# One-hot matrices of a graph kernel: four per VectorE instruction, compared against a row held in PSUM

## The diff under test

VectorE makes the one-hots of a whole group by one `tensor_tensor` of up to 128x512 elements, both operands broadcast: the row 0..127, read from PSUM bank 1, into which it is copied at the start of each layer, and the column of destinations from `rdcol`. The instruction for the next group is issued after the second visit of a group, behind the accumulation of the visit before the group. `hot_made` counts groups, and TensorE waits for it before the first visit of a group only.

```diff
@@ TensorE, visits
                             for u in range(b0, b0 + n):
                                 gv = (g * 2 + q) * HG + u
-                                pe.wait_ge(s["hot_made"], gv + 1)
+                                if u == b0:
+                                    pe.wait_ge(s["hot_made"], (g * 2 + q) * NBT + bi + 1)
                                 pe.wait_ge(s["weighted"], gv + 1)
@@ VectorE, layer_start
                         dve.sem_inc(s["dve_paused"], 1)
+                        v.tensor_copy(banks[1][:, 0:P], iota_row[:, :])
                         v.memset(nodes[:, :, :], 0.0).then_inc(s["nodes_cleared"], 1)
@@ VectorE, visits
-                        def one_hot(u):
-
-                            v.tensor_scalar(hot[:, u % 8, :], iota_row[:, :],
-                                            rdcol[:, bass.ds(first + q * HG + u, 1)], None, ALU.is_equal)\
-                                .then_inc(s["hot_made"], 1)
-                        for u in range(LEAD):
-                            one_hot(u)
+                        def one_hots(bi):
+
+                            b0, n = BATCH[bi]
+                            v.tensor_tensor(hot[:, b0 % 8:b0 % 8 + n, :], banks[1][:, 0:P].unsqueeze(1).broadcast_to([P, n, P]),
+                                            rdcol[:, bass.ds(first + q * HG + b0, n)].unsqueeze(2).broadcast_to([P, n, P]),
+                                            ALU.is_equal).then_inc(s["hot_made"], 1)
+                        one_hots(0)
                         for bi, (b0, n) in enumerate(BATCH):
                             for u in range(b0, b0 + n):
-                                if u + LEAD < HG:
-                                    one_hot(u + LEAD)
                                 if u >= 2:
                                     accumulate(u - 2)
+                                if u == b0 + 1 and bi + 1 < NBT:
+                                    one_hots(bi + 1)
```

## The computation

```python
h = h_in @ Wl
a = (h @ asl)[src_f] + (h @ adl)[dst_f] + ea_f @ (Wel @ ael)
a = jnp.where(a > 0, a, 0.2 * a)
m = jax.ops.segment_max(a, dst_f, num_segments=n)
ea = jnp.exp(a - m[dst_f])
denom = jax.ops.segment_sum(ea, dst_f, num_segments=n)
alpha = ea / denom[dst_f]
out = jax.ops.segment_sum(h[src_f] * alpha[:, None], dst_f, num_segments=n) + bl
mu = jnp.mean(out, axis=-1, keepdims=True)
var = jnp.var(out, axis=-1, keepdims=True)
out = (out - mu) * jax.lax.rsqrt(var + 1e-05) * gl + bel     # x 3 layers; result: layernorm(x + out)
```

## Where the time went without the edit

| | us |
|---|---|
| median of 3 runs (lowest, highest) | 6473.78 (6460.05, 6486.06) |
| profiled execution, its own time | 6482.78 |
| its span | 6481.0 |
| TensorE matmul busy | 4197.5 (65%) |
| VectorE busy | 3577.5 (55%) |
| ScalarE busy | 1924.7 (30%) |
| GpSimd busy | 4578.4 (71%) |
| of that, 4783 gathers (L541), mean 950 ns | 4545.4 |
| 4836 one-hots (L1326), mean 305 ns | 1379.3 |
| 4836 accumulations (L1321), mean 295 ns | 1425.1 |
| matmuls of visits (L742), idle before them put down to the one-hots | 254.4 |

### One profiled run, no edit

One profiled execution on the slowest core, in us unless ns is written; L12 is line 12 of the kernel. 1 busy time (PEld: TensorE's weight loads), 2 busy tenths in 40 slices (PEclk: granted clock), 3 DMA queues, 4 the chain that ended last, 5 costly groups with the idle time before them and its releaser, 6 DMA issues.

```text
span 6481.0 us, 165241 instructions
## 1 busy us (share of the span) xinstructions
PE 4197.5 (65%) x20857; PEld 3585.4 (55%) x20858; DVE 3577.5 (55%) x13807; ACT 1924.7 (30%) x6115; POOL 4578.4 (71%) x4824
## 2 busy tenths in 40 slices
PE   7788778888886535656655556653666655556655
PEld 7777777777775424444444444543444444444444
DVE  4455554555556735555555555573555555555557
ACT  2333443344433312222222222221222222222224
POOL 5677777777777277777777777727777777777772
PEclk6566675666655655555555555565555555555555
DMA  7444444444443122222223222212222223222232
GB/s 203 125 132 133 138 145 127 132 135 135 133 126 101 55 80 82 81 81 81 81 81 90 86 81 81 82 54 80 81 81 81 81 81 89 87 81 81 81 88 59
DMA packets 301567, 633.97 MB, mean 98 GB/s; under 512 B 124785, under 2 KB 175633, under 8 KB 300977
## 3 DMA queue, kind: packets, MB, share of 16 engines
q0 software_dynamic: 154064, 315.68, 18.5%
q1 hardware_dynamic: 85609, 201.68, 9.2%
q10 hardware_dynamic: 61304, 111.49, 5.4%
HBM read 604.92 MB, written 23.54 MB: 97 GB/s over the span
## 4 chain that ended last, share of the span: by engine, by line
POOL 44%; PE 27%; issue 19%; DVE 6%; ACT 1%; DMA 1%; DVEq 1%; ACTq 0%; POOLq 0%; SPq 0%
POOL ring L541 44%; PE bank L742 11%; PE bank L621 7%; PE bank L630 5%; PE bank L685 2%; ACT ring L982 1%; DVE hot L1326 1%; DVE nodes L1082 1%; DVE nodes L1321 0%; DVE stats L1090 0%; DMA tnat<-tcol 0%; DVEq L1321 0%; DVE hbuf L1135 0%; DVE ring L1292 0%; DVE bmax L1271 0%
## 5 line engine op out<-in xcount | busy, mean ns | idle before, releaser
L541 POOL DMA_INDIRECT ring<-table,ixs x4783 | 4545.4, 950 | 1756.1 <-issue 1666.6
L742 PE MATMUL bank<-ring,hot 128*128 (+1 forms) x9672 | 2632.9, 440 | 514.6 <-DVE hot L1326 254.4
L742 PEld LDWEIGHTS bank<-ring,hot 128*128 128x128 f32 x9672 | 2154.6, 313 | 745.8 <-issue 710.7
L1321 DVE TENSOR_TENSOR nodes<-nodes,bank 128x134 f32 x4836 | 1425.1, 295 | 1379.6 <-PE bank L742 965.8
L982 ACT ACTIVATE ring<-ring,wcol (+1 forms) x4836 | 1452.7, 388 | 149.7 <-DVE ring L1292 136.9
L1326 DVE TENSOR_SCALAR hot<-iota_row,rdcol 128x128 f32<-128x128 f32 x4836 | 1379.3, 305 | 68.8 <-issue 34.6
L970 ACT ACTIVATE wrow<-diff 62x128 f32<-62x128 f32 x81 | 25.0, 309 | 3335.3 <-DVE diff L1280 3279.3
L685 PE MATMUL bank<-dsplit,hot_t 128*128 x4836 | 683.1, 183 | 329.9 <-issue 84.8
L685 PEld LDWEIGHTS bank<-dsplit,hot_t 128*128 128x128 bf16 x4836 | 531.3, 118 | 604.8 <-issue 529.0
L697 PE MATMUL bank<-ident,scol 128*62 128x128 f32 (+1 forms) x81 | 31.8, 393 | 908.8 <-DVE scol L1239 908.8
L621 PEld LDWEIGHTS bank<-vcol,eat 128*128 128x128 f32 (+1 forms) x3136 | 593.0, 281 | 6.2 <-issue 5.7
(11 more groups left out here) (201 smaller groups left out, 1462.1 us busy)
## 6 DMA issues: line engine op xcount, KB each, us to landing
rdall<-rdrows SPq DMA_DIRECT2D x158, 992.0 KB
ring<-table SPq DMA_DIRECT2D x6400, 0.5 KB
ea<-in_edge_attr ACTq DMA_DIRECT2D x197, 512.0 KB
ring<-table,ixs POOLq DMA_INDIRECT x4783
traw<-tnat SPq DMA_DIRECT2D x1488, 1.5 KB
table<-hbuf SPq DMA_DIRECT2D x36, 256.0 KB, 2.3
strow<-struct SPq DMA_DIRECT2D x80, 77.5 KB
tirow<-tirows SPq DMA_DIRECT2D x54, 93.0 KB
```

The costliest lines, as they stand in the source:

```text
L541: p.indirect_dma_start(ring[:, h * G + k, 0:ROW], None, table, bass.IndirectOffsetOnAxis(ixs[:, h, k:k + 1], 0))\
L742: t.matmul(visit_sum(u), hot[:, u % 8, :], ring[:, bass.ds(h * G + q * HG + u, 1), :], start=True, stop=True)\
L1321: v.tensor_tensor(own, own, visit_sum(u), ALU.add)\
```

## A guess before measuring

Bounds taken: GpSimd's gathers in most of layers 1 and 2, TensorE in the edge stage, VectorE and TensorE at layers' ends. 6474 + 30 (+16 halves, +14 ends) = 6504, called 6500 us, range 6468 to 6530.

## Measured

Faster: a run takes 0.87% less time than it did.

The changed kernel is faster: median 6411.56 us (6406.6 to 6422.31, 6 runs) against 6466.91 us (6450.73 to 6505.73, 6 runs); ratio 0.9913, 95% interval [0.9885, 0.9941]. Its profiled execution has a span of 6409.8 us, 71.2 us less than that of before. The medians lie 55 us apart: the profiled execution of the kernel before lay above its median (6482.78 us, at a granted clock of 0.546), so some 16 of the 71 us between the two profiles are scatter.

A forecast was written before the change was run, and what follows sets the result against it.

The forecast's parts named there:

- most of layers 1 and 2 should not move: From 2350 to 3900 us GpSimd's gathers alone bound, one every 1.25 us; the change touches nothing there, so no gain.
- the waits taken out give nothing: Within an edge-stage group, one-hots stand a group ahead and TensorE's eight pieces run without a gap: three waits fewer gain nothing.
- The later start of a half: Each half begins with a whole group instead of one one-hot, 0.37 us later; 44 halves bound by TensorE: +16 us.
- At the layers' ends: After the last gathers, VectorE and TensorE set the pace: 3 x 3 halves of 2.3 us, partly hidden: +14 us.
- The strongest way to the other side: VectorE's shorter busy time frees picks and accumulations, 0.3 us for some 70 layer-end groups, half delays hidden: 6440 us; chance 0.07.

## Afterwards

### Why the prediction was wrong

The forecast was 6500 us, slower by half a per cent; measured were 6411.56 us, 0.9% faster. In short: the stage with edge items, the first 22 superblocks of layer 0, was forecast 16 us slower through later starts of its halves and got 75.5 us faster in the profiles, because TensorE's groups of four visits are shorter at 2.4 GHz and more of them run at it. Point by point:

- **The change touches nothing that GpSimd's gathers wait for, so most of layers 1 and 2 should not move.** The waits were read rightly, the durations were taken as fixed. A gather fell from 950 to 947 ns, 15.6 us over 4,783 of them. The merged instruction pays only with the compared row in PSUM: with the row in SBUF a gather took 967 ns and the kernel 6484.50 us. The first 23 superblocks of layers 1 and 2 went from 1763.7 and 1764.6 us to 1758.3 and 1758.4; SyncE's fetches, now level with the gathers in the chain, may cap the rest.
- **Within a group of the stage with edge items TensorE's pieces run without a gap, so the waits taken out give nothing, and each half only begins 0.37 us later: +16 us.** This is the step that failed. It holds for groups at 1.2 GHz, which take 4.53 us in every kernel. At 2.4 GHz the groups took 3.39 us, with gaps at the picks, the small matmuls for the next superblock, each of which there starts only behind the register instructions before it. In the three kernels whose TensorE stream has 1,108 or 2,340 instructions at the visits that only wait, such a group takes 3.34 to 3.39 us; in the six that have at most 30, 3.15 to 3.21, and putting one wait per group into the kernel before was enough for it. And the time at 2.4 GHz in this stage was taken as fixed: it went from 403 to 589 us, the granted clock from 1000 to 1900 us from 0.59 to 0.67. Halves at the lower clock take about 33 us, the others 24 to 29.
- **The main cause** of the measured outcome is therefore the stage with edge items. Its 22 superblocks took 1765.7 us and now take 1690.2, 76.8 us each on average, close to the 76.5 us that a superblock takes in the layers where the gathers set the pace; GpSimd waits 18.3 us for a free half of `ring`, the buffer of gathered rows, instead of 71.8. Of the 75.5 us some 16 are given back in the superblocks behind, up to the last half of the layer: they catch up with gathers made ahead, and now there is less to catch up with (232.8 us instead of 216.5). Putting one wait per group into the kernel before, and nothing else, took the ring's wait to 21.0 us and the kernel to 6438.61 us, about half of the gain; the remaining 27 us against the changed kernel are mostly the gathers, 4550.3 us there and 4529.8 in the changed kernel. The 53.5 us of the ring's wait are those of the two profiles, 71 us apart; between the medians, 55 us apart, it will have been less.
- **The later start of a half.** It is there: from the last visit of a half to the first of the next within a superblock TensorE's gap went from 3.3 to 3.9 us to 3.8 to 4.5 us, some 0.5 us where 0.37 was forecast. But once the gathers set the pace it is hidden: with the halves' early start put back the changed kernel took 6404.01 us, which the scatter does not tell from 6411.56.
- **At the layers' ends the merged instruction delays each half by 2.3 us, partly hidden: +14 us.** The mechanism was right and the size off. The merged instruction took 667 ns (estimate 0.65 us) and spreads two accumulations to 0.82 us as forecast. But between the two copies of weights in the last superblock of each layer, which is one half, 30.0, 30.1 and 30.1 us became 30.6, 30.8 and 30.8: 0.6 to 0.7 us. VectorE had been idle there before, waiting for TensorE's sums: 15.8 us between 2070 and 2330 us.
- **The strongest way to the other side** was named as freed picks and accumulations, 6440 us. The direction was right, with a chance of 0.07, and the picks did close up, but not because VectorE was less busy: with VectorE unchanged and one wait per group they closed up as well. What it lacked were TensorE's instruction stream and the clock.

How closely the time goes with the clock is plain from the unchanged kernel: over 31 runs of it the granted clock ran from 0.541 to 0.560 and the time from 6497 to 6430 us, correlation -0.94, 4.1 us for each 0.001. The mean was 0.549; the changed kernel has 0.560. The clock alone does not give the time, though: the kernel with one wait per group also has 0.560 and took 6438.61 us, and with the row in SBUF it was 0.559 and 6484.50 us. A kernel before with nothing but a useless copy in front of each half also came to 0.556 and was no slower. The Trainium skill, "TensorE: Matmul & The Clock Gate", section "Part 1: The HAM clock gate", has the engine go to the full clock once it has been busy for a while; the trace does not bear that out here, since from 1562 to 1632 us TensorE was 98% busy with matmuls and stayed at 1.2 GHz.

What stays open is which halves get the higher clock. A lighter TensorE stream went with more of it, and so did a copy that only delays; a later start alone does not explain it, since the changed kernel with its early start had the most (653 us). How much of the 186 us more at 2.4 GHz each part of the change brings was not separated. Nor is it settled why four waits per group cost 35 us in the kernel with single one-hots and nothing with merged ones: the first brought 1,108 instructions into TensorE's stream and the second 30, but the kernel before has 2,340 and is no slower than the first.

### What to carry to other kernels

- Where an engine's clock has two levels, read a stage at both: a stream that has no gap at the lower clock may be bound by its instructions at the higher one, and an instruction saved there counts. Look in the trace whether a wait is an instruction of its own. Before forecasting, look how far the clock and the time of the same kernel scatter together.
- An instruction of VectorE with both inputs in SBUF may cost nothing on VectorE and still lengthen some of the gathers that GpSimd issues. If gathers set the pace, try one input in PSUM: 73 us here for where a 128-element row lies.
- Once a change lets one stage reach the pace of the next limit, here the gathers, more speed there is hidden; account on the queue that runs throughout.

### What the runs showed of the hardware

- TensorE busy 68.37 of 70 us stayed at 1.2 GHz through a whole superblock, while other halves with the same work rose to 2.4 GHz, most of them 3 to 13 us after their start, some only after 17 to 26 us.
- A 128x512 f32 comparison took 667 ns with its row in PSUM and 671 ns with it in SBUF; the gathers beside it took 947 and 967 ns.
- The gathers took 950 ns beside 4,836 single 128x128 f32 comparisons from SBUF.
- A wait of TensorE can be an instruction of its own or ride on another one: 2,340 instructions of 51 ns that only wait in the kernel before; 1,108 with four waits per group for the last one-hot, at a cost of 35 us against one wait; 30 and no time with four waits per group in the changed kernel.
